# A gated cross-attention block: the prologue in another order, and the FFN weights' sizes taken in the batches

## The diff under test

- SyncE loads K's weights and batch 0's context by chunks, each with its own semaphore, and then x, Wq and Wv; the small loads move from ScalarE's queue to SyncE's.
- ScalarE makes the high parts in the prologue and VectorE the low parts of K's weights and the context; TensorE accumulates batch 0's eight key blocks chunk by chunk.
- The first four batches' queries are written straight into the rows of `q4` for batch 0, besides `q_parts`.
- V, the second half of the queries and batch 1's first four key blocks stand between batch 0's heads, so batch 1's boundary has none of these keys.
- The sizes of the FFN weights are taken by VectorE in iterations 1 to 6, a third of a weight in each, in two pieces. The load goes into `ctx_raw` before the next context does.
- The total of the sizes is formed in iteration 7.

The diff, cut to its core:

```diff
         @block.sync
         def _(sp):
-            sp.dma_start(wk_raw[:], wk).then_inc(wk_in, 16)
-            sp.dma_start(ctx0_raw[:], ctx_t[0]).then_inc(ctx0_in, 16)
-            sp.dma_start(xn[:], x.rearrange("b s d -> s b d")).then_inc(x_in, 16)
+            for c in range(C):
+                sp.dma_start(wk_raw[:, c], wk[:, c]).then_inc(wk_in[c], 16)
+                sp.dma_start(ctx0_raw[:, c], ctx_t[0, :, c]).then_inc(ctx0_in[c], 16)
+                if c == 1:
+                    sp.dma_start(xn[:], x.rearrange("b s d -> s b d")).then_inc(x_in, 16)
...
+            def query_rows(g):
+
+                sp.wait_ge(q_split, g + 1)
+                for r, part in ((0, 0), (1, 0), (2, 1)):
+                    sp.dma_start(f32(q4[r::4, :, g, :]), f32(q_buf(g)[:, 0, part, :])).then_inc(q_in, 16)
+
+            def load_seen(b):
+
+                a, n = seen_cols(b)
+                sp.dma_start(ctx_raw[:].rearrange("p c n -> p (c n)")[:, 0:n], flat_w[(b - 1) // 3][:, a : a + n]).then_inc(seen_in, 16)
...
             for b in range(1, B):
                 i = b - 1
                 sp.wait_ge(ctx_split, 8 * (b + 1))
-                if b + 1 < B:
-                    sp.dma_start(ctx_raw[:], ctx_t[b + 1]).then_inc(ctx_in, 16)
+                if b <= SEEN:
+                    load_seen(b)
                 else:
                     sp.dma_start(wo_raw[:], wo).then_inc(wo_in, 16)
...
                 for u in range(4):
                     stack_keys(b, u)
+                if b == 1:
+                    sp.wait_ge(qk_ready, H)
+                    load_q(1)
+                if b <= SEEN:
+                    sp.wait_ge(w_seen_done, 2 * b)
+                    sp.dma_start(ctx_raw[:], ctx_t[b + 1]).then_inc(ctx_in, 16)
...
         # TensorE, prologue
-            for u in range(KU):
-                key(0, u)
...
-            for kt in range(KT):
-                value(0, kt)
-            for h in range(H):
-                qk(0, h)
...
+            for c in range(C):
+                pe.wait_ge(wk_split, c + 1)
+                pe.wait_ge(ctx_split, 2 * (c + 1))
+                for u in range(KU):
...
+            for b in range(HB):
+                transpose_x(b)
+            for n in range(G):
+                query(n)
+            value(0, 0)
+            value(0, 1)
+            qk(0, 0)
+            value(0, 2)
...
+            query(7)
+            qk(0, 11)
+            key(1, 0)
+            qk(0, 12)
+            key(1, 1)
...
         # ScalarE, prologue
-            def size_of(n):
-
-                t = w_seen[:, n % 2]
-                act.wait_ge(seen_in[n % 2], 16 * (n // 2 + 1))
-                nc.scalar.activation(t, t, ACT.Abs, accum_out=w_abs[:, n // PARTS, n % PARTS : n % PARTS + 1]).then_inc(w_seen_done, 1)
...
         # VectorE
+            def size_of(b, n):
+
+                w, t = divmod(b - 1, 3)
+                width = seen_cols(b)[1]
+                cols = (slice(0, THIRD // 2), slice(THIRD // 2, width))[n]
+                dve.wait_ge(seen_in, 16 * b)
+                dve.tensor_reduce(w_abs[:, w, 2 * t + n : 2 * t + n + 1], ctx_raw[:].rearrange("p c n -> p (c n)")[:, cols], AX.X,
+                                  ALU.add, apply_absolute_value=True).then_inc(w_seen_done, 1)
...
+            for b in range(1, B):
+                i = b - 1
...
+                features(i)
+                if i:
+                    key_low(b, 0)
+                    if b <= SEEN:
+                        size_of(b, 0)
+                    key_low(b, 1)
+                    finish(i - 1, G - 1)
+                    key_low(b, 2)
+                    if b <= SEEN:
+                        size_of(b, 1)
+                    key_low(b, 3)
+                else:
+                    size_of(b, 0)
+                    size_of(b, 1)
+                log_temperature(i)
```

More of the change, by code:

```diff
@@ L228, in flamingo_block @@
         att.close()
-        x_in, wk_in, wv_in, wq_in = sem("x_in"), sem("wk_in"), sem("wv_in"), sem("wq_in")
-        small_in, ctx_in, ctx0_in = sem("small_in"), sem("ctx_in"), sem("ctx0_in")
+        x_in, wv_in, wq_in = sem("x_in"), sem("wv_in"), sem("wq_in")
+        wk_in, ctx0_in = [sem(f"wk_in{c}") for c in range(C)], [sem(f"ctx0_in{c}") for c in range(C)]
+        bk_in, small_in, ctx_in = sem("bk_in"), sem("small_in"), sem("ctx_in")
         q_kept, q_in, qs_in = [sem("q_kept0"), sem("q_kept1")], sem("q_in"), sem("qs_in")
@@ L234, in flamingo_block @@
         x2_in, wo_in, bo_in, stored = (sem(n) for n in ("x2_in", "wo_in", "bo_in", "stored"))
-        w1_in, w2_in, seen_in = [sem(f"w1_in{n}") for n in range(4)], [sem(f"w2_in{n}") for n in range(3)], [sem("seen_in0"), sem("seen_in1")]
+        w1_in, w2_in, seen_in = [sem(f"w1_in{n}") for n in range(4)], [sem(f"w2_in{n}") for n in range(3)], sem("seen_in")
         k_ready, v_ready, qk_ready, st_ready, pv_done = (sem(n) for n in ("k_ready", "v_ready", "qk_ready", "st_ready", "pv_done"))
@@ L292, in v_bank, with t_bank, q_buf, q_bank @@
         def v_bank(b, kt):
-            return (6, 4, 5, 6, 4, 5)[kt] if b == 0 else (4, 5, 6, 6, 6, 6)[kt]
+            return 4 + kt % 2 if b == 0 else (4, 5, 6, 6, 6, 6)[kt]
+        def t_bank(b):
+            return (0, 1, 0, 1, 6, 7, 4, 5)[b]
+        def q_buf(n):
+            return q_hl[n if n < G else n % 2]
+        def q_bank(n):
+            return n % 2 + (6 if n >= G else 2)
+        def seen_cols(b):
+            a = THIRD * ((b - 1) % 3)
+            return a, min(THIRD, FT * D - a)
         def h_bank(n):
@@ L341, in load_q, with keep_q @@
                     sp.dma_start(f32(q4[r::4]), q_parts[b, part]).then_inc(q_in, 16)
-            sp.wait_ge(rows_set, 1)
-            for u in range(KU):
-                stack_keys(0, u)
-            for n in range(2 * G):
+            def keep_q(n):
                 half, m = divmod(n, G)
@@ L350, in _ @@
                 sp.dma_start(q_parts[b0 : b0 + HB, :, :, m].rearrange("b s p q -> p b s q"),
-                             f32(q_hl[n % 2][:])).then_inc(q_kept[n % 2], 16)
+                             f32(q_buf(n)[:])).then_inc(q_kept[n % 2], 16)
+            def query_rows(g):
[5 more added lines that the diff above has]
+                sp.dma_start(ctx_raw[:].rearrange("p c n -> p (c n)")[:, 0:n], flat_w[(b - 1) // 3][:, a : a + n]).then_inc(seen_in, 16)
+            sp.wait_ge(rows_set, 1)
+            sp.wait_ge(slots_set, 1)
+            for u in range(KU):
+                stack_keys(0, u)
+            sp.wait_ge(wk_split, C)
+            for n in range(G):
+                query_rows(n)
+            for n in range(G):
+                keep_q(n)
+            for s in q_kept:
+                sp.wait_ge(s, 16 * (G // 2))
+            sp.dma_start(ctx_raw[:], ctx_t[1]).then_inc(ctx_in, 16)
+            for n in range(G, 2 * G):
+                keep_q(n)
             for s in q_kept:
                 sp.wait_ge(s, 16 * G)
[L354 to L358, removed]
             for b in range(1, B):
@@ L418, in _ @@
             pool.memset(ones[:], 1.0).then_inc(consts_done, 1)
-            chain.link(pool.memset(f32(k4[:, 2:RING]), 1.0))
+            chain.link(pool.memset(f32(k4[:, 2:4]), 1.0))
             pool.memset(f32(q4[:]), 0.0).then_inc(rows_set, 1)
[L422 to L428, removed]
+            pool.wait_ge(wq_hi_done, 1)
+            pool.tensor_tensor(by_dim(wq_lo)[:, 0 : 2 * G], natural(wq_raw)[:, 0 : 2 * G], f32(by_dim(wq_hi)[:, 0 : 2 * G]),
+                               ALU.subtract).then_inc(wq_split, 1)
+            pool.wait_ge(wv_hi_done, 1)
             pool.tensor_tensor(wv_lo[:], wv_raw[:], f32(wv_hi[:]), ALU.subtract).then_inc(wv_split, 1)
@@ L461, in add_bias @@
                                    ALU.add).then_inc(o_added, 1)
[L463 to L470, removed]
             pool.wait_ge(ctx_in, 16)
@@ L478, in _ @@
                 split_part(c, 1)
+            pool.wait_ge(q_ready, 2 * G)
+            chain.link(pool.memset(f32(k4[:, 0]), 1.0))
+            for s in q_kept:
+                pool.wait_ge(s, 16 * G)
+            chain.link(pool.memset(f32(k4[:, 1]), 1.0))
+            pool.memset(f32(qs4[:]), 0.0).then_inc(rows_set, 1)
+            pool.wait_ge(small_in, 16 * SMALL)
+            pool.wait_ge(bo_in, 16)
+            pool.wait_ge(gate_done, 1)
+            pool.tensor_scalar(bo_g[:], bo_g[:], gate[0:SQ, 2:3], 0.0, ALU.mult, ALU.add).then_inc(bo_g_done, 1)
             def scale_w1(a):
@@ L708, in pair @@
                         sums(i, k // 3 - 1)
-            for u in range(KU):
-                key(0, u)
[L712 to L725, removed]
-                    pe.wait_ge(k_lo_done, 4)
[L727 to L734, removed]
@@ L735, in _, with transpose_x @@
-            for kt in range(KT):
-                value(0, kt)
-            for h in range(H):
-                qk(0, h)
-                if h == 11:
-                    pe.wait_ge(w_tot_done, 1)
```

(326 more changed lines are left out.)

111 lines of the change are left out of this document (36 added, 75 removed).

## The computation

```python
Q = linear(layernorm(x), Wq, bq); K = linear(ctx, Wk, bk); V = linear(ctx, Wv, bv)   # by heads
qk = einsum('bhqd,bhkd->bhqk', Q, K)
scores = qk / sqrt(32); probs = softmax(scores)
feats = stack([scores.mean((-2, -1)), scores.max(-1).mean(-1), probs.var(-1, ddof=1).mean(-1)])
log_t = clip(linear(gelu(linear(gelu(linear(feats, w1, b1)), w2, b2)), w3, b3), log(0.1), log(10))
attn = softmax(qk / (2 * exp(log_t)))
x = x + tanh(g_xattn) * linear(attn @ V, Wo, bo)
scale = 1 / clip(mean(abs(w)), 1e-5)                # for each FFN weight w, the whole tensor
wq = clip(round(w * scale), -1, 1) / scale
x = x + tanh(g_ffn) * ffn(layernorm(x))             # bit_linear, depthwise conv, silu, bit_linear
```

## Baseline

| | before |
|---|---|
| median of three runs | 770.49 us (768.63 to 772.88) |
| the profiled execution | 771.21 us, span 768.1 us |
| mean granted TensorE clock | 0.915 |
| TensorE busy | 637.8 us (83%) |
| VectorE (DVE) busy | 516.8 us (67%) |
| ScalarE (ACT) busy | 404.7 us (53%) |
| GpSimd (POOL) busy | 350.9 us (46%) |
| chain that ended last | PE 56%, DVE 17%, ACT 10%, DMA 6% |

### Its profile

How to read it: one execution, slowest core, us unless ns; L and a number is a source line. 1 busy time by engine, 2 the same in 40 slices (tenths; PEclk the granted TensorE clock), 3 DMA queues, 4 the chain that set the end, 5 groups by cost and what they waited for, 6 DMA issues and landing times.

```text
span 768.1 us, 13090 instructions
## 1 busy us (share of the span) xinstructions
PE 637.8 (83%) x4902; PEld 533.2 (69%) x4902; DVE 516.8 (67%) x1074; ACT 404.7 (53%) x718; POOL 350.9 (46%) x341
## 2 busy tenths in 40 slices
PE   0766946999899899889899989989964877987786
PEld 0766825888788788779779868878852656876642
DVE  6953369587387577667838747757754766388987
ACT  0234564566366456556536636645652568598700
POOL 9500125068148437616905823852575557233300
PEclk9978965999999999999999999999976885898899
DMA  9377961631621622343162161152536004000002
GB/s 249 128 254 195 263 205 56 203 117 34 225 78 41 209 97 70 113 146 118 33 226 96 51 228 61 59 167 99 198 80 204 28 1 137 1 1 0 1 19 67
DMA packets 51169, 87.57 MB, mean 114 GB/s; under 512 B 14942, under 2 KB 42718, under 8 KB 49058
## 3 DMA queue, kind: packets, MB, share of 16 engines
q1 hardware_dynamic: 43076, 73.02, 29.4%
q10 hardware_dynamic: 8030, 13.72, 5.6%
HBM read 41.35 MB, written 4.92 MB: 60 GB/s over the span
## 4 chain that ended last, share of the span: by engine, by line
PE 56%; DVE 17%; ACT 10%; DMA 6%; issue 4%; POOL 3%; SPq 1%; ACTq 1%; POOLq 0%; DVEq 0%
PE psum L568 33%; PE psum L669 8%; PE psum L654 6%; PE psum L686 5%; DMA w_seen<-in_f_w 3%; DMA k<-kl 3%; DVE neg_max L1279 2%; DVE g_act L1565 2%; PE psum L901 2%; POOL e_sum L448 2%; DVE e_stats L1285 1%; DVE g_q L1566 1%; ACT w_seen L965 1%; ACT e L1013 1%; ACT g_size L1237 1%
## 5 line engine op out<-in xcount | busy, mean ns | idle before, releaser
L448 POOL TENSOR_TENSOR e_sum<-e_sum,e 128x400 f32<-128x400 f32 (+1 forms) x128 | 134.3, 1049 | 64.9 <-ACT e L1025 58.7
L1279 DVE TENSOR_REDUCE neg_max<-psum 100x1 f32<-100x722 f32 x128 | 114.3, 893 | 69.3 <-PE psum L654 69.3
L1013 ACT ACTIVATE e<-psum,neg_max 100x722 f32<-100x722 f32 x128 | 110.2, 863 | 80.2 <-DVE neg_max L1279 79.5
L1285 DVE BATCH_NORM_STATS2 e_stats<-e 100x6 f32<-100x361 f32 x256 | 123.4, 525 | 8.9 <-ACT e L1013 8.8
L568 PE MATMUL psum<-ctx_lo,wk_hi 128*128 128x360 f32 (+1 forms) x256 | 90.9, 355 | 24.4 <-POOL ctx_lo L425 24.4
L448 POOL TENSOR_TENSOR e_sum<-e 128x400 f32<-128x400 f32 x32 | 34.0, 1062 | 162.5 <-ACT e L1025 147.0
L669 PEld LDWEIGHTS psum<-qs,k 128*128 128x128 f32 (+1 forms) x768 | 95.9, 190 | 12.6 <-ACT e L1025 11.5
L669 PE MATMUL psum<-qs,k 128*128 128x100 f32 (+1 forms) x768 | 95.0, 268 | 7.9 <-ACT e L1025 7.8
L654 PE MATMUL psum<-k,q 128*100 128x362 f32 (+1 forms) x256 | 74.1, 378 | 25.5 <-ACT e L1013 21.1
L1025 ACT ACTIVATE e<-psum 128x400 f32<-128x400 f32 x192 | 86.2, 502 | 13.3 <-PE psum L669 11.8
L568 PE MATMUL psum<-ctx_hi,wk_hi 128*128 128x360 f32 (+1 forms) x256 | 88.0, 344 | 0.0
(11 more groups left out here) (177 smaller groups left out, 1216.9 us busy)
## 6 DMA issues: line engine op xcount, KB each, us to landing
k<-kh SPq DMA_DIRECT2D x64, 181.0 KB, 3.1
ctx_raw<-in_ctx_t SPq DMA_DIRECT2D x8, 1444.0 KB, 7.6
k<-kh SPq DMA_DIRECT2D x64, 180.0 KB, 3.5
w_seen<-in_f_w ACTq DMA_DIRECT2D x16, 512.0 KB, 4.5
k<-kl SPq DMA_DIRECT2D x32, 181.0 KB, 4.3
k<-kl SPq DMA_DIRECT2D x32, 180.0 KB, 4.0
q<-q_parts SPq DMA_DIRECT2D x24, 200.0 KB, 3.1
qs<-q_soft_hl ACTq DMA_DIRECT2D x24, 200.0 KB, 2.3
```

Source lines behind the costliest of these rows:

```text
L448: pool.tensor_tensor(acc, e2[0:n, (v - 1) % NE, :] if kt == 1 else acc, e2[0:n, v % NE, :], ALU.add).then_inc(e2_added, 1)
L1013: nc.scalar.activation(e1[:, h % 2, :], scores_of(h % 2), ACT.Exp, bias=neg_max[:, stat_col(h) : stat_col(h) + 1]).then_inc(e1_ready, 1)
L1279: dve.tensor_reduce(neg_max[:, s : s + 1], scores_of(h % 2), AX.X, ALU.max, negate=True).then_inc(max_done, 1)
L1285: last = dve.bn_stats(e_stats[:, h, n, :], e1[:, h % 2, HALF * n : HALF * (n + 1)])
```

## Measured

The kernel now needs 4.7% more time.

The change makes the kernel slower: 807.33 us (803.14 to 808.44, four runs) against 770.0 us for the kernel before on the same chip, a ratio of 1.0469 over the single runs (95% interval 1.0428 to 1.0511).

The account below looks back on a forecast made before the run. The prediction took TensorE to bound the kernel's chain. From 770.5 us it took off 32 for the prologue and added 52 for five boundaries, giving 790.5; it forecast 790 us, range 772 to 802.

Parts of the forecast that it names:

- The matmuls start 10.4 us late at each of five boundaries: Boundaries of batches 2 to 6: temperature matmuls wait for load, first size piece, low keys and division, 10.4 us late.
- Five boundaries cost 52 us, and this is all that the sizes cost: Steady batches: late temperature matmuls at the boundaries of batches 2 to 6 add 52 us; no other cost of the sizes.
- The prologue saves 32 us: Prologue: batch 1's scores begin at about 118 us instead of 149.8, 32 us saved.
- Waits of 23 us and a start near 10 us in the prologue: Prologue: TensorE starts near 10 us, does some 85 us of the same matmuls, and has 23 us of waits left.
- The strongest way to the other side: Prologue saves 45 us, boundaries lose only 8 us each (40 added): 765 us; faster by over 0.5% had chance 0.12.

## Afterwards

### Why the prediction was wrong

The forecast was slower, 790 us with a range of 772 to 802; 807.33 us were measured. The direction and the mechanism of the main wait held; the sum was 17 us short: 14 in the price of the sizes and 4 in the saving of the prologue (the kernel before was half a microsecond faster this time).

The main cause of the outcome is a wait in VectorE's in-order queue. The sizes of the FFN weights are read through the context buffer, whose load can go only when the context split is finished, and the size pass stood ahead of the division that TensorE's temperature matmuls need. In the kernel after, TensorE waited 55.3 us for that division in five times, up to 11.2 each, against 1.2 each before. With the division and the low keys before it put ahead of the size pass, and nothing else changed, the kernel took 770.2 us: 37 us came back, and a shorter wait behind the same load, about 3 us a boundary, took its place.

- *The matmuls start 10.4 us late at each of five boundaries.* Measured: 11.07 us of wait at batch 3's boundary where 1.20 stood, 9.9 more; over the five, 55.3 less 6.0. Landing (6.8 us against the 7.1 taken), size piece (1.57 against 1.7) and low keys and division (1.5 against 1.6) were read rightly.
- *Five boundaries cost 52 us, and this is all that the sizes cost.* This step failed: it took one wait as the whole price of moving the sizes. With the sizes left out altogether, and the rest of the change kept, the kernel took 741.5 us, so they cost 66 us, 14 more than forecast. In the traces of these two kernels the five batches differ by 62.2 us. TensorE's longer waits for the division are 49.3 of them, close to the forecast; 10.0 are longer busy time with the same matmuls, and 2.9 all its other idle time (9.0 us of waits for the softmax queries' rows stand where the kernel without sizes has 6.0 of other short waits). Another 3.5 us were lost at batch 1's boundary, which the forecast put at nothing. Two causes of this loss had no term in the forecast.
- The first is a collision of transfers. The context's load, which used to go when the split ended, now follows the second size piece and sits 2 us ahead of the softmax queries' rows. The rows' landing went from 2.3 to 5.2 us, and TensorE waited 10.9 us for them in six times. Holding the context's load until the rows had landed took the kernel from 807.3 to 795.0 us, and the landing back to 2.3 us. The Trainium skill states in "DMA: Bandwidth & Descriptors", section "Issuing engines are not separate DMA queues", that transfers started by different engines run on the same 16 DMA engines and interleave; here the rows come from ScalarE's queue and the context from SyncE's, and the 5.2 against 2.3 us agree with it.
- The second is the clock. With the gaps of 11 us the granted clock of a batch was 0.87 to 0.91 instead of 0.97 to 1.00, and TensorE was busy 305.6 us in the five batches against 295.5 without the sizes. This was not tested by itself and is not a cost beside the waits: with the division first the busy time fell by 3.6 us, with the context's load held back by 3.2, and with both by 5.8, so a part of what each of these changes gave back is clock. Which gaps bring it stays open: right behind the 11 us gap of batch 3 the granted clock was 0.59 for 4.3 us, and in before it was 0.59 for 4.2 us at the same place, behind 1.2 us of idle time.
- The two changes together took the kernel to 755.7 us. The 14 us that are left above the kernel without sizes show mostly as TensorE's wait for the row maxima (11.4 us in the five batches) and 4.3 us of busy time.
- *The prologue saves 32 us.* It brought 28, with ScalarE's size pass gone: the kernel after without the sizes took 741.5 us, against 769.8 before. The point in time that the step named was right, batch 1's scores at 118 us; they began at 117.83 in after. What was off is the mark in before, read as 149.8. TensorE's rows of before have these scores at 145.24; 149.85 was a later step of the same batch, an exponent of ScalarE. The first of these scores in before, and in after:

```profile
145.24 0.50 PE L654 MATMUL psum<-k,q 128*100 128x362 f32 x2
```

```profile
117.83 0.92 PE L713 MATMUL psum<-k,q 128*100 128x362 f32 x2 [3.18 <-DMA q<-q_parts]
```

- *Waits of 23 us and a start near 10 us in the prologue.* TensorE began at 8.75 us and was busy 86.7 of the 117.8 us, so 31 us idle in all against 33 forecast. 3.7 us of that were a wait for the third chunk of K's weights, which landed late (16.7 us after its issue, right behind the 1.6 MB load of x).
- *The strongest way to the other side*, 45 us saved and 8 us lost a boundary: neither came. The saving was 28 us, and each boundary lost 12 us.

The terms as measured: 770 - 28 + 66 = 808 us. It closes by itself, since both terms are differences to the kernel without sizes.

### What to carry to other kernels

Work off the critical path that waits for a transfer belongs behind everything in its in-order queue that the bottleneck engine needs next; a size pass of 1.6 us and the load ahead of it kept TensorE waiting 10 us longer at each boundary by standing two places too early, and moving it took 37 us off the kernel. When a buffer takes on a second use, follow both of its transfers to their new instants and ask what they now share the DMA engines with: the context's load, moved behind the sizes, made the queries' rows late. The Trainium skill advises in "DMA: Bandwidth & Descriptors", section "Rules for kernel authors", to issue a transfer early and to wait for it late. Issuing early was not open to a load that must first wait for its buffer, and VectorE's 48.5 us of idle time ahead of the sums show what that leaves; waiting later was open, and the 37 us agree with the advice. To compare stages of two traces, take the same instruction on the same engine in both as the mark.

### What the runs showed of the hardware

In this kernel a small chunk behind a large load landed late. The third chunk of K's weights, 256 KB, was issued at 3.49 us, just behind 1.6 MB of x, and landed 16.7 us later; more of K's weights and of the context and the 2 MB of Wq and Wv were issued behind it in the meantime. In the kernel before, the whole of K's weights, 1 MB, issued first, had landed 5.2 us after issue. No run varied the order of these loads by itself. The chain of waits of after has it as its longest piece in the prologue (start, us):

```profile
3.49 16.71 DMA wk_raw<-in_wk
```

A transfer of 200 KB took 2.3 us with no context load in flight, and 5.2 us when 1.4 MB had been issued 2 us ahead of it from another engine's queue (medians). A transfer need not be large to suffer: the 6.2 KB of row maxima that follow the 200 KB ones went from 1.8 to 5.0 us. The first of them in after was issued with the context's load and that of the queries' rows under way, and took 8.4 us:

```profile
116.58 8.39 DMA qs<-max_rows
```
